# Four stores moved from SyncE's queue to GpSimd's, and one PSUM copy from ScalarE to VectorE, in an attention and feed-forward layer

## The chip, the cores and the metric

The kernel runs on all 8 cores of one Trainium2 chip, each on its own eighth of the tokens, with no traffic between them. The metric is the device time in microseconds of the slowest core; less is better.

## The reference

One layer on x of shape 16 x 4096 x 1024, float32. The attention branch and the feed-forward branch both start from the same normalised input, and both are added to x:

```python
xn = _layernorm(x, axis=-1)
x = x + _L0_attn_ref(xn, ln_g, ln_b, w_qkv, w_out) + _L0_ffn_ref(xn, w_gate, w_up, w_down)
```

The attention normalises once more, projects to a shared q/k and a v (8 heads of 64), rotates, and lets each window of 128 tokens look at itself and its two neighbours; then a softmax, the product with v and the output projection. The feed-forward branch quantises activations to 8-bit steps per token and weights to -1, 0, 1:

```python
def _act_quant(x):
    scale = 127.0 / jnp.clip(jnp.max(jnp.abs(x), axis=-1, keepdims=True), 1e-05)
    return jnp.clip(jnp.round(x * scale), -128.0, 127.0) / scale
gate = jax.nn.silu(_bitlinear(x, w_gate))          # 1024 -> 4096
return _bitlinear(gate * _bitlinear(x, w_up), w_down)   # 4096 -> 1024
```

## The kernel before

Each core has 8192 tokens, 64 tiles of 128. The program runs in stages with a barrier of all engines between A and B and between B and C.

- Ahead of A, the weights are read, quantised and written back to DRAM in bfloat16.
- Stage A, per tile: VectorE takes the two normalisations of `xb` (L570 to L622), the first of which, `xn`, is stored to `xn_buf` (L625); then comes the attention of the tile three back (`emit_attn`), whose result plus x is stored from `pasb` to `pa_buf` (L550); then the projections and rotations of the tile itself. The load of `xb` for two tiles ahead (L728) is issued last; there are six `xb` buffers.
- Stage B, per tile t: SyncE issues the load of `xnin` for tile t+1 (L845; two buffers, freed when `xqb` has been written, L814). VectorE quantises it (`emit_xq`, L786 to L814). TensorE makes eight blocks of gate and up (`pG` L857, `pU` L866, two PSUM buffers each); ScalarE applies silu (L873), VectorE multiplies into `h_sb` (L883). TensorE transposes the next tile's `xqb`, and ScalarE copies that out of PSUM. Then VectorE takes the maximum of `h_sb` (L890) and quantises it in three passes (L907, L913, L917) into the one `hq_sb` buffer, which is stored to `hq_buf` (L924).
- Stage C, per tile t: SyncE issues the loads of `hqin` and `pain` for t+1 (L983, L989; two buffers each, freed by the transposes and by `ysb`); `emit_hqT(t+1)` transposes `hqin` with 32 transposes of 128x128 into the two PSUM buffers `pT`, four to a buffer, each buffer copied into `hqTt` by ScalarE (L277 in `tp_block`) before it is used again; TensorE makes the 64 matmuls of the down projection of tile t into `pD` (L998); VectorE adds and scales into `ysb` (L1007, two buffers), which is stored (L1016).

Each engine works through its own instructions in the order in which they were emitted, and `E("sync", ...)` puts a DMA into SyncE's order: its wait holds up everything emitted after it on that engine. So in B the order on SyncE is load `xnin(t+1)`, store `hq(t)`, load `xnin(t+2)`, and in C it is load `hqin(t+1)`, load `pain(t+1)`, store `y(t)`, load `hqin(t+2)`. TensorE's order in C is transposes of t+1, down matmul of t, transposes of t+2. GpSimd has no work but four small memsets at the start and the barriers.

Waits are semaphores with counts; a buffer's next writer takes its waits from `P.wait_free`:

```python
            if t + 1 < NT:
                pr2 = (t + 1) % 2
                wl = P.wait_free(("hq_in", pr2))
                E("sync", (lambda e, t2=t + 1: e.dma_start(
                    out=hq_in[t2 % 2][:],
                    in_=hq_buf[t2 * 128:(t2 + 1) * 128, :])),
                  waits=wl, incs=[(LdHq[pr2], 16)])
```

Of the kernel before, what the change touches and what calls it, by code (L numbers as in the profile page):

```python
# [156 lines left out]
def build_nc(n_seq, wps):  # L157
# [27 lines left out]
    with st:  # L185
        P = Prog(nc, st)
        E = P.emit
# [59 lines left out]
        Tp = S("Tp"); Vev = S("Vev")  # L247
# [9 lines left out]
        Vqp = S("Vqp")  # L257

        def tp_block(in_tiles, out_slices, bank_ids, fillsem, evacsem,
                     extra_first_waits=(), evac_dtkey=None, part64=False):  # L260
            nb = len(bank_ids)
            for i, ap_in in enumerate(in_tiles):
                b = bank_ids[i // 4]
                wl = list(extra_first_waits) if i == 0 else []
                if i % 4 == 0:
                    wl += P.wait_free(("pT", b))
                dst = pT[b][0:64, (i % 4) * 128:((i % 4) + 1) * 128] if part64 \
                    else pT[b][:, (i % 4) * 128:((i % 4) + 1) * 128]
                E("tensor", (lambda e, dst=dst, ap_in=ap_in: e.transpose(  # L269
                    out=dst, in_=ap_in, identity=ident[:])),  # L270
                  waits=wl, incs=([(Tp, 1)] if i % 4 == 3 else []))
                if i % 4 == 3:
                    tp_here = Tp.n
                    out_ap, out_name = out_slices[i // 4]
                    src = pT[b][0:64, :] if part64 else pT[b][:]
                    wl2 = [(Tp, tp_here)] + P.wait_free(("ev", out_name))
                    E("scalar", (lambda e, out_ap=out_ap, src=src: e.copy(  # L277
                        out=out_ap, in_=src)),
                      waits=wl2, incs=[(Vev, 1)], writes=[out_name])
                    P.set_free(("pT", b), (Vev, Vev.n))  # L280
            return Vev.n

        for k in tabs:
            E("sync", (lambda e, d=tabs[k], s=cap[k]: e.dma_start(out=d[:], in_=s)),
              incs=[(LdC, 16)])
# [7 lines left out]
        for s0 in range(5):  # L293
            E("vector", (lambda e, v=vaug[s0]: e.memset(
                v[:].rearrange("p (h c) -> p h c", c=65)[:, :, 64:65], 1.0)),
              writes=[f"vaug{s0}"])

        for c in range(8):
# [4 lines left out]
              waits=[(Vqp, max(0, Vqp.n - 1)), (TbeC, max(0, TbeC.n - 1))],  # L303
              incs=[(qp, 16)])
            qp_t = qp.n
            for nb in range(2):
                E("tensor", (lambda e, stg=stg, c=c, nb=nb: e.matmul(
                    out=pQO[0:1, nb * 512:(nb + 1) * 512],
                    lhsT=bsbuf[:, c:c + 1], rhs=stg[:, nb * 512:(nb + 1) * 512],
                    start=(c == 0), stop=(c == 7))),  # L310
                  waits=([(qp, qp_t), (LdC, ldc_all)] if nb == 0 else []),
                  incs=([(TbeC, 1)] if nb == 1 else []))
            E("vector", (lambda e, stg=stg, c=c: e.tensor_scalar(
                out=wqkv_sb[c][:], in0=stg[:, 0:D], scalar1=gsbuf[:, c:c + 1],
                scalar2=None, op0=OP.mult)),
              waits=[(qp, qp_t), (TbeC, TbeC.n), (LdC, ldc_all)],
              incs=[(Vqp, 1)], reads=[f"wstage{c % 2}"], writes=[f"wqkv{c}"])
        E("vector", lambda e: e.tensor_copy(out=beff[:], in_=pQO[0:1, :]),
          waits=[(TbeC, 8)], incs=[(Vqp, 1)], writes=["beff"])
        for c in range(4):  # L320
# [4 lines left out]
              waits=[(Vqp, max(0, Vqp.n - 1))], incs=[(qp, 16)])  # L325
            E("vector", (lambda e, stg=stg, c=c: e.tensor_copy(
                out=wout_sb[c][:], in_=stg[:, 0:D])),
              waits=[(qp, qp.n)], incs=[(Vqp, 1)],
# [3 lines left out]
        for (wt, nch, N, qbuf, col) in ((wgT, 8, DI, wqg_buf, 0),  # L332
                                        (wuT, 8, DI, wqu_buf, 1),
                                        (wdT, 32, D, wqd_buf, 2)):
            for c in range(nch):
# [4 lines left out]
                  waits=[(Vw1, max(0, Vw1.n - 1)), (Vqp, vqp_prep)],  # L340
                  incs=[(lw, 16)])
# [9 lines left out]
              incs=[(Tw, 1)])  # L351
# [66 lines left out]
        def emit_attn(tp):  # L418
# [116 lines left out]
            for nb in range(2):  # L535
# [11 lines left out]
                op0=OP.mult, op1=OP.add)),  # L547
              waits=[(Tout, tout_h), (StPa[par], StPa[par].n)],
              incs=[(Vpa, 1)], writes=[f"pasb{par}"])
            E("sync", (lambda e, par=par, tp=tp: e.dma_start(  # L550
                out=pa_buf[tp * 128:(tp + 1) * 128, :], in_=pa_sb[par][:])),
              waits=[(Vpa, Vpa.n)], incs=[(StPa[par], 16)])
            P.set_free(("xb", tp % 6), (Vpa, Vpa.n))
# [7 lines left out]
        for t in range(NT):  # L561
# [60 lines left out]
              waits=wlx2, incs=[(Sxn2, 1)], writes=[f"xn2b{par}"])  # L622
            sxn2_t = Sxn2.n
            P.set_free(("stats", par), (Sxn2, sxn2_t))
            E("sync", (lambda e, par=par, t=t: e.dma_start(  # L625
                out=xn_buf[t * 128:(t + 1) * 128, :], in_=xn_sb[par][:])),
              waits=[(Sxn, sxn_t)], incs=[(StXn[par], 16)])
            if t >= 3:
# [209 lines left out]
        for t in range(NT):  # L838
# [49 lines left out]
            if t + 1 < NT:  # L888
# [32 lines left out]
              reads=["h_sb"], writes=["hq_sb"], incs=[(Gq, 1)])  # L921
            gq_t = Gq.n
            P.set_free(("h_sb",), (Gq, gq_t))
            E("sync", (lambda e, t=t: e.dma_start(  # L924
                out=hq_buf[t * 128:(t + 1) * 128, :], in_=hq_sb[:])),
              waits=[(Gq, gq_t)], incs=[(StHq, 16)])

# [37 lines left out]
        def emit_hqT(tt):  # L965
            par = tt % 2
            wl = [hq_loaded[tt], (LdWd, ldwd_all)] + P.wait_free(("hqT", par))
            tp_block(
                [hq_in[par][:, c * 128:(c + 1) * 128] for c in range(32)],
                [(hqT[par][:, b * 512:(b + 1) * 512], f"hqT{par}_{b}")  # L970
                 for b in range(8)],
                [0, 1, 0, 1, 0, 1, 0, 1], Tp, Vev, extra_first_waits=wl)
            vehq_at[tt] = Vev.n
            P.set_free(("hq_in", par), (Tp, Tp.n))

# [2 lines left out]
        for t in range(NT):  # L978
            par = t % 2
# [7 lines that stand above are left out]
                hq_loaded[t + 1] = (LdHq[pr2], LdHq[pr2].n)  # L987
                wl = P.wait_free(("pa_in", pr2))
                E("sync", (lambda e, t2=t + 1: e.dma_start(  # L989
                    out=pa_in[t2 % 2][:],  # L990
                    in_=pa_buf[t2 * 128:(t2 + 1) * 128, :])),
                  waits=wl, incs=[(LdPa[pr2], 16)])
                pa_loaded[t + 1] = (LdPa[pr2], LdPa[pr2].n)
                emit_hqT(t + 1)
            wl = [(Vev, vehq_at[t])] + P.wait_free(("pD", par))
            for nb in range(2):
                for k in range(32):
                    E("tensor", (lambda e, nb=nb, k=k, par=par: e.matmul(  # L998
                        out=pD[par][:, nb * 512:(nb + 1) * 512],
                        lhsT=hqT[par][:, k * 128:(k + 1) * 128],  # L1000
                        rhs=wdq[k][:, nb * 512:(nb + 1) * 512],
                        start=(k == 0), stop=(k == 31))),
                      waits=(wl if (nb == 0 and k == 0) else []),
                      incs=([(Td, 1)] if (nb == 1 and k == 31) else []))
            td_t = Td.n
            P.set_free(("hqT", par), (Td, td_t))
            E("vector", (lambda e, par=par, t=t: e.scalar_tensor_tensor(  # L1007
                out=y_sb[par][:], in0=pD[par][:], scalar=combs[:, t:t + 1],
                in1=pa_in[par][:], op0=OP.mult, op1=OP.add)),
              waits=[(Td, td_t), pa_loaded[t],  # L1010
                     (StY[par], StY[par].n)],
              incs=[(Vy, 1)], writes=[f"ysb{par}"])
            vy_t = Vy.n
            P.set_free(("pD", par), (Vy, vy_t))
            P.set_free(("pa_in", par), (Vy, vy_t))
            E("sync", (lambda e, par=par, t=t: e.dma_start(  # L1016
                out=y_out[t * 128:(t + 1) * 128, :], in_=y_sb[par][:])),
              waits=[(Vy, vy_t)], incs=[(StY[par], 16)])

# [50 lines left out]
```

How the kernel before makes its waits and increments, by code:

```python
            def body(e):  # L136
                for need_drain, wl, fn, incl in steps:
                    if need_drain:
                        e.drain()
                    for h, v in wl:
                        e.wait_ge(h, v)
                    inst = fn(e)
                    for h, k in incl:
                        inst.then_inc(h, k)
```

## Time and profile before

| | |
|---|---|
| median of 3 runs | 8474.2 us (8463.79 to 8498.38) |
| the profiled execution | 8480.3 us, its span on the slowest core (core 4) 8478.8 us |
| spans of the eight cores | 8444.2 to 8478.8 us |
| busy share of that span | TensorE 53%, VectorE 37%, ScalarE 16%, GpSimd 0% |
| bytes moved by DMA | 498.65 MB, all but 4.5 MB of it from SyncE's queue |

The profile is one execution as the hardware profiler recorded it. PE is TensorE's matmuls, PEld its weight loads, DVE VectorE, ACT ScalarE, POOL GpSimd, SP SyncE with SPq its queue. Busy shares are means over stages with different limits, so the rows below are taken from stretches of one stage. An idle time is named with what ended it. PEclk is the clock granted to TensorE as a share of its upper level. A row of windows holds start and end, length, then the busy us of PE, PEld, DVE, ACT and POOL with their instructions, PEclk, the DMA engines' mean busy share and GB/s. A row of waits holds who waited for whom, the total us, how often, and the longest. A row of a timeline holds start, us, engine, line, operation, and in brackets the idle time before it with what ended it; the ends of matmuls are modelled, so successive ones seem to overlap.

### The profile page before, as it was taken

The numbers are of one execution on the slowest core, as the hardware profiler recorded it, in microseconds if no ns is written. First come the engines' busy times: TensorE is split into PE (matmuls) and PEld (weight loads), VectorE is DVE, ScalarE is ACT, GpSimd is POOL, SyncE is SP. The second block draws the span as 40 slices with busy tenths as digits, with TensorE's granted clock in tenths as the row PEclk, the third lists the DMA queues.
The fourth block names the chain that finished last, engine by engine and source line by source line (L and its number), as shares of the span: only waits on it lengthen the run. The fifth ranks groups of instructions, "written<-read, shape, count | busy, mean of one in ns | idle before, by whom it ended". The sixth has DMA issues, their size and how long they took to land.

```text
span 8478.8 us, 70090 instructions; the slowest of 8 cores (8444.2 to 8478.8 us)
## 1 busy us (share of the span) xinstructions
PE 4479.3 (53%) x23340; PEld 2179.9 (26%) x23340; DVE 3139.2 (37%) x5025; ACT 1335.8 (16%) x2498; POOL 0.2 (0%) x4
## 2 busy tenths in 40 slices
PE   0001444444444444366666666666666566666667
PEld 0000222222222222222222223232222233333333
DVE  3443444444444444344444444444444100000000
ACT  0000222222222222211111111111111111111111
POOL 0000000000000000000000000000000000000000
PEclk6555555656565656588888888888888777777878
DMA  5542110011101100210101010101010221121121
GB/s 186 211 157 95 38 38 35 35 38 38 38 35 38 38 36 35 76 60 31 38 30 38 30 38 30 38 30 38 30 38 30 104 80 70 70 80 70 70 80 65
DMA packets 104980, 498.65 MB, mean 59 GB/s; under 512 B 12403, under 2 KB 12404, under 8 KB 80052
## 3 DMA queue, kind: packets, MB, share of 16 engines
q1 hardware_dynamic: 104628, 494.16, 16.5%
q8 instruction: 196, 3.21, 0.2%
q14 instruction: 156, 1.28, 0.1%
HBM read 301.18 MB, written 192.94 MB: 58 GB/s over the span
## 4 chain that ended last, share of the span: by engine, by line
PE 41%; DVE 26%; DMA 14%; issue 6%; ACT 6%; DVEq 4%; SPq 1%; ACTq 1%
PE pD L998 11%; PE pU L866 9%; PE pG L857 7%; DMA hqin<-hq_buf 5%; DMA xnin<-xn_buf 4%; DVEq L139 4%; PE pQO L642 3%; DVE bstA L890 3%; PE pT L269 3%; PE pQO L537 3%; DMA wstage<-wdT 2%; DVE h_sb L907 2%; DVE hq_sb L917 2%; DVE h_sb L913 2%; ACT exp L465 2%
## 5 line engine op out<-in xcount | busy, mean ns | idle before, releaser
L866 PE MATMUL pU<-wuq,xqT 128*128 128x512 bf16 x4096 | 1069.3, 408 | 921.7 <-DVE h_sb L883 807.3
L857 PE MATMUL pG<-wgq,xqT 128*128 128x512 bf16 x4096 | 1011.8, 392 | 76.5 <-ACT xqT L277 76.5
L998 PE MATMUL pD<-wdq,hqTt 128*128 128x512 bf16 x4096 | 982.7, 404 | 0.0
L866 PEld LDWEIGHTS pU<-wuq,xqT 128*128 128x128 bf16 x4096 | 411.8, 103 | 1495.6 <-issue 1087.3
L883 DVE SCALAR_TENSOR_TENSOR h_sb<-pU,bstA,gsb 128x512 f32<-128x512 f32 x512 | 384.0, 750 | 1108.0 <-PE pU L866 1093.3
L438 PE MATMUL pS<-krot,qrot 128*128 128x128 bf16 x1504 | 255.1, 281 | 971.0 <-ACT exp L465 971.0
L1007 DVE SCALAR_TENSOR_TENSOR ysb<-pD,combs,pain 128x1024 f32<-128x1024 f32 x64 | 82.2, 1284 | 1784.6 <-PE pD L998 1784.6
L873 ACT ACTIVATE gsb<-pG,bstA 128x512 f32<-128x512 f32 x512 | 351.9, 687 | 2467.1 <-PE pG L857 1203.4
L269 PE MATMUL pT<-ident,hqin 128*128 128x128 bf16 x2048 | 271.2, 301 | 637.7 <-DMA hqin<-hq_buf 569.1
L857 PEld LDWEIGHTS pG<-wgq,xqT 128*128 128x128 bf16 x4096 | 410.0, 101 | 603.5 <-issue 172.2
L998 PEld LDWEIGHTS pD<-wdq,hqTt 128*128 128x128 bf16 x4096 | 423.1, 104 | 535.0 <-issue 116.2
L277 ACT COPY hqTt<-pT 128x512 bf16<-128x512 bf16 x512 | 275.7, 587 | 1574.9 <-PE pT L269 1573.6
L438 PEld LDWEIGHTS pS<-krot,qrot 128*128 128x128 bf16 x1504 | 161.4, 125 | 1028.6 <-issue 1011.8
L269 PEld LDWEIGHTS pT<-ident,hqin 128*128 128x128 bf16 x2048 | 182.7, 129 | 740.5 <-issue 714.3
L457 DVE TENSOR_REDUCE nmax<-pS 128x1 f32<-128x384 f32 (+1 forms) x512 | 269.2, 547 | 228.9 <-PE pS L451 222.8
L465 ACT ACTIVATE exp<-pS,nmax 128x384 bf16<-128x384 f32 (+1 forms) x512 | 276.2, 573 | 448.2 <-DVE nmax L457 448.2
L642 PE MATMUL pQO<-wqkv,xn2T 128*128 128x512 bf16 x1024 | 288.5, 432 | 68.0 <-ACT xn2T L277 53.6
L890 DVE TENSOR_REDUCE bstA<-h_sb 128x1 f32<-128x4096 f32 x64 | 282.9, 4420 | 5.8
L347 PE MATMUL pS<-wsums,onescol_s 128*1 128x8 f32 (+1 forms) x6 | 0.7, 190 | 512.1 <-DVE wsums L342 512.1
L537 PE MATMUL pQO<-wout,attnT 128*128 128x512 bf16 x512 | 224.8, 618 | 52.8 <-ACT attnT L277 52.8
L520 ACT COPY expT<-pT 128x384 bf16<-128x384 bf16 (+1 forms) x512 | 234.6, 473 | 96.6 <-PE pT L512 87.5
L485 PE MATMUL pA<-vaug,expT 128*128 128x65 bf16 x1504 | 167.3, 235 | 149.2 <-ACT expT L520 148.6
(86 smaller groups left out, 3826.8 us busy)
## 6 DMA issues: line engine op xcount, KB each, us to landing
hq_buf<-hq_sb SPq DMA_DIRECT2D x64, 1024.0 KB, 4.8
hqin<-hq_buf SPq DMA_DIRECT2D x64, 1024.0 KB, 6.1
wstage<-wgT SPq DMA_DIRECT2D x16, 2048.0 KB, 9.2
wstage<-wuT SPq DMA_DIRECT2D x16, 2048.0 KB, 9.3
wstage<-wdT SPq DMA_DIRECT2D x64, 512.0 KB, 3.7
xb<-x SPq DMA_DIRECT2D x64, 512.0 KB, 4.2
xn_buf<-xn SPq DMA_DIRECT2D x64, 512.0 KB, 2.6
pa_buf<-pasb SPq DMA_DIRECT2D x64, 512.0 KB, 2.8
```

Source lines behind the costliest of these rows:

```text
L139: e.drain()
L269: E("tensor", (lambda e, dst=dst, ap_in=ap_in: e.transpose(out=dst, in_=ap_in, identity=ident[:])), waits=wl, incs=([(Tp, 1)] if i % 4 == ...
L438: ks=ks: e.matmul(out=bank[:, c * 128:(c + 1) * 128], lhsT=qrot[par4][c][:, h * 128:(h + 1) * 128], rhs=krot[ks][:, h * 128:(h + 1) * 128] ...
L465: e.activation(out=exp_sb[h][:, lo:hi], in_=bank[:, lo:hi], func=AF.Exp, bias=nmax[hp][:], scale=1.0)),
L537: E("tensor", (lambda e, nb=nb, k=k, par=par: e.matmul(out=pQO[:, nb * 512:(nb + 1) * 512], lhsT=attnT[par][:, k * 128:(k + 1) * 128], rhs ...
L642: E("tensor", (lambda e, nb=nb, k=k, par=par: e.matmul(out=pQO[:, nb * 512:(nb + 1) * 512], lhsT=xn2T[par][:, k * 128:(k + 1) * 128], rhs= ...
L857: E("tensor", (lambda e, n=n, k=k, par=par, np_=np_: e.matmul(out=pG[np_][:], lhsT=xqT[par][:, k * 128:(k + 1) * 128], rhs=wgq[k][:, n * 5 ...
L866: E("tensor", (lambda e, n=n, k=k, par=par, np_=np_: e.matmul(out=pU[np_][:], lhsT=xqT[par][:, k * 128:(k + 1) * 128], rhs=wuq[k][:, n * 5 ...
L873: E("scalar", (lambda e, np_=np_, stt=stt: e.activation(out=g_sb[np_][:], in_=pG[np_][:], func=AF.Silu, scale=stt[:, 3:4])), waits=[(Tg, t ...
L883: e.scalar_tensor_tensor(out=h_sb[:, n * 512:(n + 1) * 512], in0=pU[np_][:], scalar=stt[:, 4:5], in1=g_sb[np_][:], op0=OP.mult, op1=OP.mult)),
L890: E("vector", (lambda e, stt=stt: e.tensor_reduce(out=stt[:, 5:6], in_=h_sb[:], axis=AX.X, op=OP.max, apply_absolute_value=True)), reads=[ ...
L998: E("tensor", (lambda e, nb=nb, k=k, par=par: e.matmul(out=pD[par][:, nb * 512:(nb + 1) * 512], lhsT=hqT[par][:, k * 128:(k + 1) * 128], r ...
```

## The change

Four stores are emitted on GpSimd instead of SyncE: `pa_buf` (stage A), `xn_buf` (stage A), `hq_buf` (stage B) and `y` (stage C). They wait for the same semaphores and raise the same ones. In stage C the copies of the transposed `hqin` from PSUM to `hqTt` are made by VectorE (`tensor_copy`) instead of ScalarE (`copy`); the other users of `tp_block` keep ScalarE. No arithmetic, buffer or wait is changed otherwise.

```diff
         def tp_block(in_tiles, out_slices, bank_ids, fillsem, evacsem,
-                     extra_first_waits=(), evac_dtkey=None, part64=False):
+                     extra_first_waits=(), evac_dtkey=None, part64=False,
+                     evac_eng="scalar"):
...
-                    E("scalar", (lambda e, out_ap=out_ap, src=src: e.copy(
-                        out=out_ap, in_=src)),
-                      waits=wl2, incs=[(Vev, 1)], writes=[out_name])
+                    if evac_eng == "scalar":
+                        E("scalar", (lambda e, out_ap=out_ap, src=src: e.copy(
+                            out=out_ap, in_=src)),
+                          waits=wl2, incs=[(Vev, 1)], writes=[out_name])
+                    else:
+                        E("vector", (lambda e, out_ap=out_ap, src=src:
+                                     e.tensor_copy(out=out_ap, in_=src)),
+                          waits=wl2, incs=[(Vev, 1)], writes=[out_name])
...
-            E("sync", (lambda e, par=par, tp=tp: e.dma_start(
+            E("gpsimd", (lambda e, par=par, tp=tp: e.dma_start(
                 out=pa_buf[tp * 128:(tp + 1) * 128, :], in_=pa_sb[par][:])),
...
-            E("sync", (lambda e, par=par, t=t: e.dma_start(
+            E("gpsimd", (lambda e, par=par, t=t: e.dma_start(
                 out=xn_buf[t * 128:(t + 1) * 128, :], in_=xn_sb[par][:])),
...
-            E("sync", (lambda e, t=t: e.dma_start(
+            E("gpsimd", (lambda e, t=t: e.dma_start(
                 out=hq_buf[t * 128:(t + 1) * 128, :], in_=hq_sb[:])),
...
-                [0, 1, 0, 1, 0, 1, 0, 1], Tp, Vev, extra_first_waits=wl)
+                [0, 1, 0, 1, 0, 1, 0, 1], Tp, Vev, extra_first_waits=wl,
+                evac_eng="vector")
...
-            E("sync", (lambda e, par=par, t=t: e.dma_start(
+            E("gpsimd", (lambda e, par=par, t=t: e.dma_start(
                 out=y_out[t * 128:(t + 1) * 128, :], in_=y_sb[par][:])),
```

## Rows read from the trace of the kernel before

**Rows 1.** Windows: the steady stretches of stage B and stage C.

```profile
3700.00:6500.00 2800.00, 1839.85 (x8122) 798.28 (x8121) 1313.43 (x1378) 392.30 (x597) 0.00 (x0) 0.85 0.10 34
6700.00:8478.00 1778.00, 1197.67 (x5920) 581.52 (x5920) 79.60 (x62) 262.86 (x488) 0.00 (x0) 0.80 0.20 73
```

**Rows 2.** Waits within stage C, 6670 to 8440 us.

```profile
DVE ysb L1007 <- PE pD L998: 1684.3, 61, 29.2
...
PE pT L269 <- DMA hqin<-hq_buf: 523.1, 62, 9.3
```

**Rows 3.** Waits within stage B, 3700 to 6560 us.

```profile
PE pU L866 <- DVE h_sb L883: 792.3, 61, 13.7
DVE bstA L786 <- DMA xnin<-xn_buf: 378.7, 61, 6.8
```

**Rows 4.** Waits of SyncE's own queue, whole span.

```profile
SPq L141 <- DVE hq_sb L917: 2958.7, 64, 74.6
SPq L141 <- DVE ysb L1007: 1740.7, 64, 37.2
```

**Rows 5.** Timeline of one tile of stage C.

```profile
7400.70 1.01 PE L269 MATMUL pT<-ident,hqin 128*128 128x128 bf16 x8 [8.70 <-DMA hqin<-hq_buf]
7401.38 1.07 ACT L277 COPY hqTt<-pT 128x512 bf16<-128x512 bf16 x2 [24.60 <-PE pT L269]
...
7402.11 1.07 PE L269 MATMUL pT<-ident,hqin 128*128 128x128 bf16 x8 [0.40 <-ACT hqTt L277]
...
7405.79 14.83 PE L998 MATMUL pD<-wdq,hqTt 128*128 128x512 bf16 x64
...
7420.86 1.28 DVE L1007 SCALAR_TENSOR_TENSOR ysb<-pD,combs,pain 128x1024 f32<-128x1024 f32 x1 [27.33 <-PE pD L998]
```

**Rows 6.** Timeline of one tile's end in stage B.

```profile
5022.68 2.29 DVE L913 TENSOR_SCALAR h_sb<-h_sb 128x4096 f32<-128x4096 f32 x1
...
5025.12 2.29 DVE L917 TENSOR_SCALAR hq_sb<-h_sb 128x4096 bf16<-128x4096 f32 x1
...
5027.90 0.39 SPq L845 DMA_DIRECT2D xnin<-xn_buf  x1
5033.61 1.22 DVE L786 TENSOR_REDUCE bstA<-xnin 128x1 f32<-128x1024 f32 x1 [6.19 <-DMA xnin<-xn_buf]
...
5039.49 3.57 PE L866 MATMUL pU<-wuq,xqT 128*128 128x512 bf16 x8 [13.14 <-DVE h_sb L883]
```

**Rows 7.** DMA issues: KB each, median us from issue to landing.

```profile
hq_buf<-hq_sb SPq DMA_DIRECT2D x64, 1024.0 KB, 4.8
hqin<-hq_buf SPq DMA_DIRECT2D x64, 1024.0 KB, 6.1
```

**Rows 8.** Groups by line: busy us, mean ns, idle us before.

```profile
L998 PE MATMUL pD<-wdq,hqTt 128*128 128x512 bf16 x4096 | 982.7, 404 | 0.0
...
L277 ACT COPY hqTt<-pT 128x512 bf16<-128x512 bf16 x512 | 275.7, 587 | 1574.9 <-PE pT L269 1573.6 <-issue 0.4
...
L679 DVE COPY qkraw<-pT 64x512 bf16<-64x512 bf16 x128 | 53.4, 417 | 50.0 <-PE pT L669 40.9
...
L570 DVE BATCH_NORM_STATS2 stats<-xb 128x6 f32<-128x512 f32 x64 | 44.5, 695 | 6.4 <-DMA xb<-x 4.3
```

**Rows 9.** Windows: short stretches of stage C.

```profile
6646.00:6652.00 6.00, 4.66 (x38) 3.00 (x36) 0.00 (x0) 4.39 (x9) 0.00 (x0) 0.50 0.00 0
7407.50:7420.60 13.10, 13.10 (x61) 5.78 (x59) 0.00 (x0) 0.00 (x0) 0.00 (x0) 1.00 0.01 1
7506.50:7514.50 8.00, 0.00 (x0) 0.00 (x0) 1.28 (x1) 0.00 (x0) 0.00 (x0) 0.71 0.70 258
7535.70:7544.00 8.30, 0.00 (x0) 0.00 (x0) 1.28 (x1) 0.00 (x0) 0.00 (x0) 0.80 0.69 243
```

**Rows 10.** TensorE alone: a slow down matmul, and the last two together.

```profile
7433.88 16.13 PE L998 MATMUL pD<-wdq,hqTt 128*128 128x512 bf16 x64
...
8444.41 29.85 PE L998 MATMUL pD<-wdq,hqTt 128*128 128x512 bf16 x128
```

## The prediction

> **What bounds the kernel now.** I read the stretches of the span first [rows 1]: stage B (gate, up, quantise) and stage C (down projection) each leave TensorE idle for about a third of the time (1840 of 2800 us busy, 1198 of 1778), no other engine is near full, and the DMA engines work at 0.10 and 0.20. So both stages wait on something serial. The waits of stage C [rows 2] name it: the 62 steady tiles hold 523.1 us in which TensorE waits for `hqin`, 8.44 us each, and VectorE does nothing but wait for the down matmul. In stage B [rows 3] TensorE waits 13 us per tile for `h_sb` of the next tile, and VectorE, on whose chain that hangs, itself waits 378.7/61 = 6.21 us per tile for `xnin`. In both cases the DMA is not slow, it is issued late: SyncE's queue spends 2958.7 us behind `hq_sb` and 1740.7 us behind `ysb`, 64 times each [rows 4], because one in-order queue carries stores that wait for the end of a tile and, behind them, loads whose own buffers are long free.
>
> The timeline of one tile of C shows the chain [rows 5]: 32 transposes in four rounds of 1.41 us (7400.70 to the first down matmul at 7405.79, 5.09 us), the down matmul to 7420.62, `ysb` from 7420.86 for 1.28 us, then its store, then the load of the next `hqin`, then transposes again. The timeline of B [rows 6]: `hq_sb` ends at 5027.41, its store goes out, the load of `xnin` is issued at 5027.90, and VectorE resumes only at 5033.61; TensorE has run ahead as far as its PSUM buffers allow and waits 13.14 us.
>
> **The change part by part.**
>
> *Store of `hq` (L924) to GpSimd.* SyncE's queue in B then holds only `xnin` loads. The load for tile t+2 needs the buffer that the quantisation of tile t left, one tile earlier, so it is issued a tile ahead; with a landing of some 6 us against a period of over 40 it is there. VectorE goes from L917 to L786 with the gap that it has from L913 to L917, 5025.12 - (5022.68 + 2.29) = 0.15 us [rows 6]. Saved: 6.21 - 0.15 = 6.06 us. It lies on the path: TensorE's 13.14 us wait ends with VectorE's first `h_sb` of the next tile, so it shrinks to about 7 and is not used up. 62 tiles x 6.06 = 376 us. What is late next is VectorE's own chain (reduce, three passes over `h_sb`, quantisation), which stays. The store itself has a whole tile: `hq_sb` is written again nearly 40 us later, against a landing of 4.8 us [rows 7].
>
> *Store of `y` (L1016) to GpSimd.* SyncE in C then holds `hqin(t+1)`, `pain(t+1)`, `hqin(t+2)`, ... The load of `hqin(t+2)` still stands behind `pain(t+1)`, which waits for `ysb(t-1)`: it is issued some 1.6 us after down matmul t-1 and lands 6.1 us after its issue [rows 7], while it is wanted only after down matmul t, some 20 us on. So the 8.44 us wait goes. `ysb` waits for the store two tiles back, about 40 us earlier.
>
> *Copies of `pT` to `hqTt` (L277) from ScalarE to VectorE.* A ScalarE copy takes 587 ns; the nearest VectorE row, L679, copies 64x512 bf16 out of the same PSUM buffers in 417 ns [rows 8]. A round of eight transposes, 1.41 us, falls to 1.24. But VectorE is in order: the copies of tile t+2 stand behind `ysb(t)`, which today nothing follows. `ysb` ends 0.24 + 1.28 = 1.52 us after the down matmul, so the first copy starts at about 1.59 instead of the 0.68 us of [rows 5]. From that first copy to the next down matmul today's trace has 5.09 - 0.68 = 4.41 us; three copies on the way are 0.17 shorter, so 3.90. Down matmul to down matmul is then 1.59 + 3.90 = 5.5 us with transposes at the lower clock, and 4.6 with them at the upper one (eight transposes take 5.09 - 3 x 1.41 = 0.86 at the lower; 16 of the 32 lie on this path, so half of 1.72 less). I take 5.1, since the clock falls somewhere within this stretch (below). Had the copies stayed on ScalarE it would be about 5.3: this edit is worth nothing either way, and only frees ScalarE, which nobody waits for then.
>
> *The clock.* The down matmul takes 982.7/64 = 15.35 us on average [rows 8]. At the upper level, 2.4 GHz, 61 matmuls take 13.10 us [rows 9], so 64 take 13.7; the rest is a start at 1.2 GHz. Will it start at the upper level once the 8 us gap is gone? Two rows speak against it. At the start of C two tiles' transposes run back to back, over 10 us, and the granted clock stays 0.50: transposes at this pace did not raise it. And with TensorE idle after a down matmul the mean granted clock is 0.71 over 8.0 us or 0.80 over 8.3, so it held the upper level for 0.21/0.50 x 8.0 = 3.4 to 0.30/0.50 x 8.3 = 5.0 us and then fell [rows 9]. The new stretch between down matmuls, 5.1 us, is about as long. I leave the down matmul at 15.35 us; the bounds are 13.7 and the slow one of 16.13 [rows 10].
>
> So in C, 8.44 + 5.09 = 13.53 us between down matmuls becomes 5.1: 8.43 us x 62 = 523 us. Bounds per tile: 13.53 - 4.6 + (15.35 - 13.7) = 10.6 us (655 us) and 13.53 - 5.5 - (16.13 - 15.35) = 7.3 us (450 us).
>
> *Stores of `pa` (L550) and `xn` (L625).* Behind them on SyncE stand the loads of `xb`, but two tiles ahead; VectorE lost 4.3 us to them in all 64 tiles [rows 8]. Nothing to gain in stage A, and the stores' buffers come round two tiles later.
>
> *What a store costs on GpSimd.* No row shows a GpSimd DMA. Below it is nothing, as GpSimd has no other work and each landing has a tile of slack. Above, as far as rows go, it could hold VectorE up for as long as the same store takes to land, 4.8 us in B [rows 7], 62 x 4.8 = 298 us. I take near nothing, 0 to 1.5 us per tile for the range: after `hq_sb` VectorE's first work is a 1.22 us reduce [rows 6], in A the next pass is already issued when the store may start, and in C VectorE then only reads PSUM.
>
> The Trainium skill speaks against just this: "SBUF — State Buffer", section "SBUF: two separate sides", says that GpSimd writes a DMA's descriptors through a port pair that VectorE holds during its two-port modes, and that whoever starts first blocks the other; it advises SyncE's or ScalarE's queue for such a DMA. By it the sum would lose at most a short wait per tile in B, where the quantisation passes follow; no run here shows it yet.
>
> **Sum.** The profiled execution took 8480.3 us (span 8478.8). 8480.3 - 376 - 523 = 7581; the median shown lies 6 us below that execution, so 7575 us.
>
> **The rivals.**
>
> *The clock holds through the transposes (0.18).* For it: the 3.4 to 5.0 us above nearly reach the next matmul, and the transposes may count for something. Then the down matmul takes 13.7 us and the stretch 4.6: a further (1.65 + 0.5) x 62 = 133 us, 7440. If it holds in half the tiles, 7510. Against it: the 0.50 through 10 us of transposes.
>
> *GpSimd's stores hold VectorE up in B (0.13).* At 1.5 us per tile it costs 93 us, 7670; at the whole landing 298 us, 7870. For it: VectorE's passes are the path there. Against it: the reduce that comes first.
>
> *Only the issue time is saved (0.02).* If the loads were late for their own landing rather than for their place in the queue, moving a store would win one issue per tile, 0.39 us [rows 6] x 62 x 2 = 48 us: 8426. Against it: both waits begin when the store's producer ends [rows 4, 6]. "DMA: Bandwidth & Descriptors" of the Trainium skill, "Rules for kernel authors", says that spreading DMAs over issuing engines saves only issue time. That is the same forecast; here the trace disagrees, since what is saved is a wait for a semaphore ahead of the load.
>
> *Slower (0.03).* Denser matmuls on all eight cores could make the chip grant the lower clock within the matmul runs. At half the clock the down matmul costs 27.4 us, 12 more, x 64 = 770 us, and the 128 gate and up matmuls of a tile 128 x 0.215 = 27.5 more, some 24 beyond what already runs cold, 1540 us: 2310 in all, against 899 gained. It decides from 39% of the matmuls on; with half of them, 8730. Against it: the granted clock is 1.00 through a run of 13 us, and the last two down matmuls, 128 matmuls with no transposes between, took 29.85 us, 27.5 at the upper level plus one slow start [rows 10].
>
> **Numbers.** The forecast of 7575 has 0.64. Taking in the clock that holds in most tiles (7460) and a hold-up of about 1.5 us in B (7680), 8 in 10 lie within 7460 to 7680. About 0.5%, 42 us, is what a measurement of this kernel tells from no change. Faster 0.96, same 0.01 (a gain eaten by a mishap of just its size), slower 0.03.
>
> **What the profile after would show.** Right: no wait of L786 for `xnin` and none of L269 for `hqin` but the first; a period of `hq_sb` shorter by 6 us and of `ysb` near 20.5; SyncE's waits gone from `hq_sb`; TensorE's wait for `h_sb` near 7 us; copies at L277's new form near 420 ns with the first one right behind `ysb`; stage A unchanged. Wrong: L805 to L814 or L619 longer than now (the port), a down matmul far from 15.35 us (the clock), `hqin` still waited for, or a GpSimd store landing tens of us late.

## The result, and the profile after

The changed kernel took 7598.8 us (median of 8 runs, 7590.4 to 7629.8) against 8497.6 us of the kernel before (8 runs): ratio 0.8952, 95% interval 0.8935 to 0.8968. The forecast was 7575 us, a ratio of 0.894 to the 8474.2 us it started from, with 7460 to 7680 as the range. The profiled execution took 7596.6 us, its span on the slowest core (core 7) 7595.0 us, so the span is 884 us shorter; the forecast took off 899. In some executions of these kernels, the one before among them, cores are granted a lower clock and take longer, and one such execution of the last kernel below (6786.5 us) is left out of its median.

The waits of the changed kernel over the whole span (total us, times, longest), against [rows 2, 3]:

```profile
POOL hq_buf L930 <- DVE hq_sb L923: 2644.4, 64, 106.7
...
PE pU L872 <- DVE h_sb L889: 416.6, 63, 6.9
...
PE pT L270 <- DVE hqTt L284: 124.0, 195, 1.7
...
DVE bstA L792 <- DMA xnin<-xn_buf: 57.0, 1, 57.0
...
PE pT L270 <- DMA hqin<-hq_buf: 51.6, 1, 51.6
```

`xnin` and `hqin` are waited for once each, at the start of their stages; before it was in every tile. TensorE's wait for `h_sb` has halved. The wait for `hq_sb` has not vanished, it has moved to GpSimd, where nothing stands behind it that anybody needs soon. SyncE's queue, against [rows 4], now waits for the buffers of its loads:

```profile
SPq L141 <- DVE xqb L820: 2470.0, 62, 45.0
SPq L141 <- DVE ysb L1014: 1215.9, 62, 20.5
```

One tile's end in stage B (timeline: start, us, engine; in brackets the idle time before), against [rows 6]:

```profile
5018.12 2.29 DVE L923 TENSOR_SCALAR hq_sb<-h_sb 128x4096 bf16<-128x4096 f32 x1
5020.33 1.21 DVE L792 TENSOR_REDUCE bstA<-xnin 128x1 f32<-128x1024 f32 x1
5020.94 0.53 POOL L930 DMA_DIRECT2D hq_buf<-hq_sb  x1 [40.31 <-DVE hq_sb L923]
...
5025.47 0.32 SPq L851 DMA_DIRECT2D xnin<-xn_buf  x1
...
5026.20 3.57 PE L872 MATMUL pU<-wuq,xqT 128*128 128x512 bf16 x8 [6.86 <-DVE h_sb L889]
```

VectorE goes from `hq_sb` to the reduce with no gap, the next load of `xnin` goes out as soon as `xqb` is written, a whole tile early, and TensorE's wait is 6.86 us where it was 13.14. One tile of stage C, against [rows 5]:

```profile
6999.92 1.28 DVE L1014 SCALAR_TENSOR_TENSOR ysb<-pD,combs,pain 128x1024 f32<-128x1024 f32 x1 [15.20 <-PE pD L1005]
6999.93 0.61 PE L270 MATMUL pT<-ident,hqin 128*128 128x128 bf16 x8 [0.26 <-PE pD L1005]
...
7001.36 0.76 DVE L284 COPY hqTt<-pT 128x512 bf16<-128x512 bf16 x2 [0.16 <-issue]
...
7001.76 0.53 POOL L1023 DMA_DIRECT2D y<-ysb  x1 [19.81 <-DVE ysb L1014]
...
7001.93 0.72 PE L270 MATMUL pT<-ident,hqin 128*128 128x128 bf16 x8 [1.40 <-DVE hqTt L284]
...
7002.99 0.71 PE L270 MATMUL pT<-ident,hqin 128*128 128x128 bf16 x8 [0.34 <-DVE hqTt L284]
...
7004.68 15.58 PE L1005 MATMUL pD<-wdq,hqTt 128*128 128x512 bf16 x64
```

The transposes start 0.26 us after the down matmul. But the copies stand behind `ysb`, as the prediction said, and TensorE pauses 1.40 us after its first eight transposes. Groups by line, against [rows 8], and the DMA issues, against [rows 7]:

```profile
L1005 PE MATMUL pD<-wdq,hqTt 128*128 128x512 bf16 x4096 | 991.0, 407 | 0.0
...
L284 DVE COPY hqTt<-pT 128x512 bf16<-128x512 bf16 x512 | 199.5, 421 | 107.9 <-PE pT L270 99.4 <-issue 5.5
```

```profile
hq_buf<-hq_sb POOLq DMA_DIRECT2D x64, 1024.0 KB, 4.2
hqin<-hq_buf SPq DMA_DIRECT2D x64, 1024.0 KB, 7.5
...
y<-ysb POOLq DMA_DIRECT2D x64, 512.0 KB, 8.3
```

The `y` store and the load of `hqin` now go out together (7001.76 us, and 7001.68 on SyncE) and land later each, 8.3 us where the store took 2.9 and 7.5 where the load took 6.1; nobody waits for them.

**Where the 884 us went.** For the stages, the first and the last start of one line over its 64 tiles, before and then after:

```profile
L917 DVE TENSOR_SCALAR hq_sb<-h_sb x64: 2293/2294/2296, 3668.5 to 6606.7; 128x4096 bf16<-128x4096 f32 x64
...
L1007 DVE SCALAR_TENSOR_TENSOR ysb<-pD,combs,pain x64: 1283/1284/1285, 6668.5 to 8474.5; 128x1024 f32<-128x1024 f32 x64
```

```profile
L923 DVE TENSOR_SCALAR hq_sb<-h_sb x64: 2293/2294/2296, 3668.7 to 6239.9; 128x4096 bf16<-128x4096 f32 x64
...
L1014 DVE SCALAR_TENSOR_TENSOR ysb<-pD,combs,pain x64: 1283/1284/1287, 6304.7 to 7587.1; 128x1024 f32<-128x1024 f32 x64
```

Stage B went from 2938.2 to 2571.2 us: 367 us, 5.83 per tile. Stage C went from 1806.0 to 1282.4: 524 us. Stage A ends where it did (3668.5 and 3668.7 are the first tile of B). The two stages won 891; 7 us were lost again between B and C (64.8 us where it was 61.8) and behind the last `ysb` (7.9 where it was 4.3).

### The profile page after: what moved, and what is told of

It reads as the page before. It is cut to its first block, busy times and chain, and to the rows that moved or that the text cites. A ratio compares the mean times of both kernels' runs of the same rounds, so it can differ in the third digit from the quotient of the medians.

```text
span 7595.0 us, 70180 instructions; the slowest of 8 cores (7564.7 to 7595.0 us)
## 1 busy us (share of the span) xinstructions
PE 4428.4 (58%) x23340; PEld 2133.0 (28%) x23340; DVE 3330.4 (44%) x5537; ACT 1059.6 (14%) x1986; POOL 136.3 (2%) x260
## 4 chain that ended last, share of the span: by engine, by line
PE 45%; DVE 27%; DVEq 7%; issue 7%; DMA 7%; ACT 5%; SPq 1%; ACTq 1%; POOLq 0%
PE pD L1005 13%; PE pU L872 10%; PE pG L863 8%; DVEq L139 7%; PE pQO L648 4%; DVE bstA L896 4%; PE pQO L543 3%; DMA wstage<-wdT 2%; PE pT L270 2%; DVE h_sb L913 2%; DVE h_sb L919 2%; ACT exp L471 2%; DVE nmax L463 2%; DMA wstage<-wgT 2%; DMA wstage<-wuT 2%
## 5 line engine op out<-in xcount | busy, mean ns | idle before, releaser
L872 PE MATMUL pU<-wuq,xqT 128*128 128x512 bf16 x4096 | 1072.2, 409 | 531.1 <-DVE h_sb L889 416.6
L863 PE MATMUL pG<-wgq,xqT 128*128 128x512 bf16 x4096 | 1032.8, 398 | 76.4 <-ACT xqT L279 76.4
L863 PEld LDWEIGHTS pG<-wgq,xqT 128*128 128x128 bf16 x4096 | 416.6, 103 | 621.7 <-issue 203.8
L270 PE MATMUL pT<-ident,hqin 128*128 128x128 bf16 x2048 | 188.2, 228 | 191.8 <-DVE hqTt L284 124.0
L284 DVE COPY hqTt<-pT 128x512 bf16<-128x512 bf16 x512 | 199.5, 421 | 107.9 <-PE pT L270 99.4
L518 PE MATMUL pT<-ident,exp 128*128 128x128 bf16 x1504 | 241.3, 309 | 0.0
```

Of the source, the lines that this page charges most:

```text
L863: E("tensor", (lambda e, n=n, k=k, par=par, np_=np_: e.matmul(out=pG[np_][:], lhsT=xqT[par][:, k * 128:(k + 1) * 128], rhs=wgq[k][:, n * 5 ...
L872: E("tensor", (lambda e, n=n, k=k, par=par, np_=np_: e.matmul(out=pU[np_][:], lhsT=xqT[par][:, k * 128:(k + 1) * 128], rhs=wuq[k][:, n * 5 ...
```

## The experiments

Baselines of the kernel before, taken beside each group of runs, lay between 8477.7 and 8491.7 us. The groups ran on different chips, so between groups the ratios compare best. Below, "the stretch" is the time from the end of one down matmul to the start of the next, worked out as (first to last `ysb`, less 63 down matmuls of mean length) / 62, as the last tile has no stretch. It was (1806.0 - 63 x 15.35)/62 = 13.5 us before and is (1282.4 - 63 x 15.48)/62 = 4.95 us after.

**The two stores one by one.** Only the `hq` store on GpSimd:

```diff
-            E("sync", (lambda e, t=t: e.dma_start(
+            E("gpsimd", (lambda e, t=t: e.dma_start(
                 out=hq_buf[...], in_=hq_sb[:])),
```

> Only the store of hq moves to GpSimd; everything else as in the kernel before. Theory (the load of xnin is late because it stands behind that store): VectorE's wait for xnin of 6.2 us per tile goes, the period of hq_sb falls from 46.6 to about 40.8 us, stage C keeps its 28.9 us: about 365 us less than before, near 8130. Rival (the gains of the two stages hang together, since GpSimd's queue as such speeds the DMA up): stage C changes too, or B gains clearly less than 365.

Measured: 8116.6 us (2 runs), ratio 0.956 (0.952 to 0.960), 361 us less where 365 were expected. `xnin` is waited for once (58.4 us, at the start), while `hqin` is still waited for in 63 tiles (581.0 us), and stage C took 1808.3 us. Then only the `y` store on GpSimd, the copies still on ScalarE:

```diff
-            E("sync", (lambda e, par=par, t=t: e.dma_start(
+            E("gpsimd", (lambda e, par=par, t=t: e.dma_start(
                 out=y_out[...], in_=y_sb[par][:])),
```

> Only the store of y moves to GpSimd; the copies out of PSUM stay on ScalarE. Theory: the wait for hqin of 8.44 us per tile goes, period of ysb from 28.9 to about 20, stage B unchanged: 510 to 560 us less than before, 7930 to 7980. Rival (part of the gain of stage C comes from the faster copies on VectorE): clearly less than 500 us.

Measured: 7902.8 us (2 runs), ratio 0.931 (0.927 to 0.935), 575 us less: over the 510 to 560 expected, and more than the 524 that stage C won with the copies moved as well. Stage B took 2932.9 us, so the stages are independent, and the moved copies are not part of C's gain; they take from it.

**Only the stores of stage A.** The same edit at `pa_buf` and `xn_buf` alone.

> Only the stores of pa and xn in stage A on GpSimd. Theory: nothing waits behind them, no difference (within 0.3%). Rival (GpSimd's descriptor work holds VectorE up in stage A, or frees the load of xb): over 30 us more, or less.

Measured: 8483.6 us (10 runs), ratio 1.0006 (0.9972 to 1.0040). No difference, as forecast.

**Order or engine?** Nothing on GpSimd, copies on ScalarE; on SyncE each load is emitted ahead of the store (`load_xn` and `load_hq` issue the loads of L845 and L983, which leave the head of the loop from the third tile on; their definitions are left out here):

```diff
+            if t + 2 < NT:
+                load_xn(t + 2)
             E("sync", (lambda e, t=t: e.dma_start(
                 out=hq_buf[...], in_=hq_sb[:])),
...
+            if t + 2 < NT:
+                load_hq(t + 2)
             E("sync", (lambda e, par=par, t=t: e.dma_start(
                 out=y_out[...], in_=y_sb[par][:])),
```

> No DMA on GpSimd and copies on ScalarE as in the kernel before; on SyncE the load of xnin for tile t+2 is emitted ahead of the store of hq(t), and the load of hqin for t+2 ahead of the store of y(t). Theory (the whole gain is the order in one queue): the same time as with the four stores on GpSimd and the copies on ScalarE, 7541 within 30 us, ratio to before 0.89. Rival (GpSimd's own queue is needed, for parallel issue or transfer): between 7700 and 8478.

Measured: 7542.3 us (4 runs), ratio 0.8888 (0.8863 to 0.8913). The comparison partner is the run with all four stores on GpSimd and the copies on ScalarE:

```diff
-                evac_eng="vector")
```

> All four stores on GpSimd, copies back on ScalarE. Theory: behind ysb the copies on VectorE start 1.68 us after the down matmul, on ScalarE about 0.75 us after it, and that outweighs the shorter copy: the stretch between down matmuls falls from 5.0 to about 4.4 us, 20 to 40 us less than the changed kernel in all. Rival (the prediction's reckoning, and that of a shorter copy): no difference to 15 us more.

Measured: 7540.9 us (4 runs), ratio 0.8897 (0.8860 to 0.8934); the changed kernel on the same chip, expected and measured:

> The changed kernel itself beside the others on one chip: ratio to before 0.895. It is there to set the run with the copies on ScalarE against it.

7594.6 us, ratio 0.8945 (0.8922 to 0.8969). So 7542 with one queue in the right order and 7541 with two queues (ratios 0.8888 and 0.8897, their intervals overlapping): the engine that issues the stores is worth nothing that these runs can tell, the order is worth all of it. With the copies on ScalarE the gains of the two stores alone, 361 and 575 us, add up to the 937 us of both. And the copies on VectorE cost 54 us, more than the 20 to 40 expected.

**Why the copies cost.** With the copies on ScalarE, one tile of C and two down matmuls further back, from TensorE's timeline:

```profile
7005.95 0.61 PE L270 MATMUL pT<-ident,hqin 128*128 128x128 bf16 x8 [0.26 <-PE pD L1004]
7006.43 4.69 ACT L279 COPY hqTt<-pT 128x512 bf16<-128x512 bf16 x8 [15.54 <-PE pT L270]
...
7007.16 0.87 PE L270 MATMUL pT<-ident,hqin 128*128 128x128 bf16 x8 [0.60 <-ACT hqTt L279]
```

```profile
6734.40 15.50 PE L1004 MATMUL pD<-wdq,hqTt 128*128 128x512 bf16 x64
...
6754.47 13.98 PE L1004 MATMUL pD<-wdq,hqTt 128*128 128x512 bf16 x64
```

```profile
L1004 PE MATMUL pD<-wdq,hqTt 128*128 128x512 bf16 x4096 | 954.7, 396 | 0.0
```

The first copy starts 0.74 us after the down matmul (1.69 on VectorE) and TensorE pauses 0.60 instead of 1.40 us. The stretch is (1233.3 - 63 x 14.92)/62 = 4.73 us against 4.95, 14 us in all. The larger part is in the down matmul: 954.7/64 = 14.92 us against 15.48, 35 us in all, since in 16 of the 64 tiles it starts at the upper clock and takes 13.98 us; the expectation had left the down matmul out and looked for a stretch of 4.4 us. Together the two are 49 of the 54 us. In the changed kernel nearly every down matmul starts at the lower clock. Windows of the tile shown above, its stretch and the start of its down matmul (start and end, length, busy us of PE, PEld, DVE, ACT, POOL, granted clock, DMA):

```profile
6999.70:7004.30 4.60, 2.29 (x28) 1.66 (x28) 3.55 (x7) 0.00 (x0) 0.53 (x1) 1.00 0.41 130
7004.70:7007.70 3.00, 3.00 (x10) 1.07 (x9) 0.69 (x2) 0.00 (x0) 0.00 (x0) 0.50 0.85 296
```

The transposes run at the upper level, and the clock falls within 0.4 us of the down matmul's start. Two more runs part the copy itself from its place. First the copies on VectorE with all stores on SyncE, so that the transposes start when `ysb` is long done:

> All stores on SyncE as before, only the copies out of PSUM on VectorE. Here the transposes start 8.4 us after the down matmul, when ysb is long done, so the shorter copy is all that is left of the edit: three rounds 0.17 us shorter each, 0.5 us per tile, 25 to 35 us less than before (0.996). Rival (VectorE's copies cost in themselves, apart from ysb ahead of them): no difference or more time.

Measured: 8403.3 us (4 runs), ratio 0.9908 (0.9877 to 0.9939), 75 to 85 us less and so over twice what was expected. The stretch lost 0.34 us, and the down matmul 0.83:

```profile
L1005 PE MATMUL pD<-wdq,hqTt 128*128 128x512 bf16 x4096 | 929.0, 389 | 0.0
```

929.0/64 = 14.52 us against 15.35. The rounds of transposes are 1.26 us apart there (7424.53 and 7425.79 in the timeline) where they were 1.41, and the down matmul behind them is at the upper clock sooner: the one that starts at 7427.86 is granted 1.00 from 7428.7 on, where the one of [rows 5], which starts at 7405.79, has 1.00 from 7407.5 on [rows 9]. The copy on VectorE is good by itself. Then the changed kernel with `ysb(t)` emitted behind the copies of tile t+2:

```diff
+                emit_hqT(t + 1)
+            if t >= 1:
+                emit_y(t - 1)
+            if t + 1 < NT:
...
-                emit_hqT(t + 1)
...
-            E("vector", (lambda e, par=par, t=t: e.scalar_tensor_tensor(
-                out=y_sb[par][:], in0=pD[par][:], scalar=combs[:, t:t + 1],
...
+            td_at[t] = td_t
+        emit_y(NT - 1)
```

(`emit_y(t)` is `ysb(t)` and its store; the load of `pain` for t+1 now stands behind `ysb(t-1)` and the transposes.)

> The changed kernel, copies on VectorE, but ysb(t) and its store are emitted behind the copies of tile t+2 instead of ahead of them. Theory (what the copies' move costs is only that they stand behind ysb, which leaves TensorE idle for 1.4 us after the first eight transposes): the first copy starts at about 0.75 us, rounds take 1.06 us, the stretch falls to 4.0 to 4.3 us, and the down matmul starts at the upper clock more often: 50 to 140 us less than the changed kernel, under the 7541 of the copies on ScalarE. Rival (VectorE's copies are bad for the stretch whatever stands ahead of them): within 25 us of the changed kernel's 7595.

Measured: 7454.5 us (4 runs), ratio 0.8784 (0.8738 to 0.8830), 140 us less than the changed kernel. Its timeline, groups and a window of stage C:

```profile
6807.39 0.61 PE L270 MATMUL pT<-ident,hqin 128*128 128x128 bf16 x8 [0.26 <-PE pD L1026]
6807.88 0.76 DVE L284 COPY hqTt<-pT 128x512 bf16<-128x512 bf16 x2 [12.84 <-PE pT L270]
6808.45 0.71 PE L270 MATMUL pT<-ident,hqin 128*128 128x128 bf16 x8 [0.45 <-DVE hqTt L284]
...
6811.12 13.98 PE L1026 MATMUL pD<-wdq,hqTt 128*128 128x512 bf16 x64
6811.73 1.28 DVE L988 SCALAR_TENSOR_TENSOR ysb<-pD,combs,pain 128x1024 f32<-128x1024 f32 x1
```

```profile
L1026 PE MATMUL pD<-wdq,hqTt 128*128 128x512 bf16 x4096 | 897.1, 380 | 0.0
```

```profile
6400.00:7400.00 1000.00, 921.33 (x5314) 448.44 (x5312) 233.01 (x495) 0.00 (x0) 29.51 (x56) 1.00 0.36 118
```

The stretch is 6811.12 - (6807.39 - 0.26) = 3.99 us in this tile, the down matmul 897.1/64 = 14.02 us on average, and the granted clock is 1.00 over 1000 us, where a window of the changed kernel has 0.92:

```profile
6400.00:7500.00 1100.00, 979.01 (x5159) 460.51 (x5158) 234.97 (x486) 0.00 (x0) 28.70 (x54) 0.92 0.32 103
```

So what the moved copies cost was their place behind `ysb`, and most of it is paid in the clock: of a tile's gain 0.96 us are in the stretch and 1.46 in the down matmul.

**Do GpSimd's DMAs hold VectorE up?** Six more stores per tile of B:

```diff
               waits=[(Gq, gq_t)], incs=[(StHq, 16)])
+            for j in range(6):
+                E("gpsimd", (lambda e, t=t, j=j: e.dma_start(
+                    out=sc_buf[t * 128:(t + 1) * 128, j * 256:(j + 1) * 256],
+                    in_=hq_sb[:, j * 256:(j + 1) * 256])),
+                  waits=[(Gq, gq_t)], incs=[(StHq, 16)])
```

> The changed kernel with six more GpSimd stores per tile in stage B, each of 256 columns of hq_sb (64 KB) into a scratch tensor that nothing reads, right behind the store of hq: GpSimd is then at work for some 7 x 0.6 us while VectorE makes its quantisation passes of xnin. Theory (a GpSimd DMA costs VectorE nothing): passes at 753, 694, 694 ns as before, time within 0.3% of the changed kernel, ratio 0.895. Rival (a pass of VectorE and GpSimd's descriptor work block each other, the rule of the Trainium skill's page SBUF, State Buffer): the passes, or the gaps ahead of them, grow by 0.5 us or more per tile, over 35 us in all; or GpSimd's issues grow while the passes run.

Measured: 7600.1 us (5 runs), ratio 0.8952 (0.8928 to 0.8975): the same as the changed kernel. Timeline of core 0:

```profile
5031.14 0.54 POOL L931 DMA_DIRECT2D hq_buf<-hq_sb  x1 [36.51 <-DVE hq_sb L924]
5031.67 4.22 POOL L935 DMA_DIRECT2D sc_buf<-hq_sb  x6
...
5032.88 0.75 DVE L812 TENSOR_SCALAR xnin<-xnin,bstA 128x1024 f32<-128x1024 f32 x1
5033.71 0.69 DVE L816 TENSOR_SCALAR xnin<-xnin 128x1024 f32<-128x1024 f32 x1
5034.55 0.69 DVE L821 TENSOR_SCALAR xqb<-xnin 128x1024 bf16<-128x1024 f32 x1
```

GpSimd issues from 5031.14 to 5035.89, across all three passes, and they take 0.75, 0.69 and 0.69 us, what they take in the kernel before. The extra issues by stretches (how many; shortest, median and longest in ns; first and last start): the two of this tile that end ahead of the first pass, the three that run beside passes, and the six of the last tile, behind which no pass follows:

```profile
L935 POOL DMA_DIRECT2D sc_buf<-hq_sb x2: 537/537/537, 5031.7 to 5032.2; - x2
L935 POOL DMA_DIRECT2D sc_buf<-hq_sb x3: 782/847/1025, 5032.7 to 5034.5; - x3
L935 POOL DMA_DIRECT2D sc_buf<-hq_sb x6: 537/537/540, 6212.4 to 6215.0; - x6
```

The same issue takes 537 to 540 ns without a pass beside it and 782 to 1025 ns with one. So GpSimd waits for VectorE and VectorE does not wait for GpSimd: the second half of the rival came, at no cost in time. In the changed kernel an `hq` store has one issue per tile, which is over (5020.94 + 0.53 = 5021.47) before the passes start, at 5023.03.

**What is left, taken away.** First the stretch: the rounds of transposes of tile t+1 are spread through the down matmul of tile t (stores on GpSimd, copies on ScalarE).

```diff
-                emit_hqT(t + 1)
...
+                    if (nb * 32 + k) % 7 == 6 and nb * 32 + k < 56 and t + 1 < NT:
+                        hqT_round(t + 1, (nb * 32 + k) // 7)
```

> Four stores on GpSimd, copies on ScalarE, and the eight rounds of transposes of tile t+1 emitted one after every seventh matmul of the down matmul of tile t. Theory (what is left between down matmuls is 4.8 us of rounds of transposes that wait for copies, and the fall of the clock in them): both go; a tile takes 13.75 us of matmuls and 2 to 3.5 us of transposes, 16 to 17 instead of 19.7 us, 170 to 230 us less than with the transposes in one piece (7541), near 7340, and the granted clock in stage C is 1.00. Rival (denser matmuls on eight cores make the chip grant less): clock below 0.95 in stage C and less than 100 us gained.

Measured: 7319.8 us (2 runs, 7291 and 7348), ratio 0.8605 (0.8535 to 0.8676). In the profiled execution, the one of 7348, a tile of C takes (7277.5 - 6296.4)/63 = 15.57 us on core 2 at a granted clock of 1.00 over 800 us (6400 to 7200); on cores 4 and 5 the clock is 0.93 over the same window, and on core 5 a tile takes 16.46 us. Then VectorE's chain in B: the quantisation of `xnin` goes between the `h_sb` instructions.

```diff
-                emit_xq(t + 1)
...
+                if t + 1 < NT and n in (2, 4):
+                    emit_xq(t + 1, part=(n - 2) // 2)
```

> As the run with the spread transposes, and in stage B the quantisation of xnin for tile t+1 is emitted between the h_sb instructions of tile t (statistics after the third block, passes after the fifth) instead of ahead of the first. Theory (VectorE's chain from the last h_sb of a tile to the first of the next is what TensorE waits for, 6.6 us): the chain loses 5 us, the period falls from 40.8 to 34 to 35.5 us, 330 to 430 us less, near 6950. Rival (VectorE is then late within the blocks): under 200 us gained.

Measured: 6866.7 us (2 runs), ratio 0.807 (0.802 to 0.813), 453 us less than the run before it and 425 less than the faster of its two executions; the period of `hq_sb` is (5810.7 - 3658.0)/63 = 34.2 us. Last, the maximum of `h_sb` by blocks:

```diff
+                E("vector", (lambda e, n=n, stt=stt: e.tensor_reduce(
+                    out=stt[:, 8 + n:9 + n], in_=h_sb[:, n * 512:(n + 1) * 512],
+                    axis=AX.X, op=OP.max, apply_absolute_value=True)),
...
-                out=stt[:, 5:6], in_=h_sb[:], axis=AX.X, op=OP.max,
-                apply_absolute_value=True)),
+                out=stt[:, 5:6], in_=stt[:, 8:16], axis=AX.X, op=OP.max)),
```

> As the run before this one, and the maximum of h_sb is taken per block of 512 behind each h_sb instruction, with one short reduce at the end, instead of one reduce of 4096 columns (4.42 us). Theory: the chain loses another 3.5 us, of which TensorE still waited for about 3: period 31 to 32.5 us, 120 to 220 us less again, near 6770. Rival: VectorE's extra instructions within the blocks delay pU and the gain is under 60 us.

Measured: 6647.7 us (3 runs), ratio 0.783 (0.777 to 0.789), 219 us less again, a period of (5578.0 - 3662.8)/63 = 30.4 us in B. TensorE now fills C and 93% of B, at the upper clock; windows of B and C:

```profile
4000.00:5500.00 1500.00, 1401.11 (x6711) 636.92 (x6710) 1130.99 (x1533) 324.06 (x493) 26.57 (x50) 1.00 0.14 53
6000.00:6600.00 600.00, 600.00 (x3692) 309.48 (x3690) 50.07 (x39) 179.90 (x308) 20.73 (x39) 1.00 0.41 135
```

It is the version that beats both kernels, 12.5% under the changed kernel.

## Why the prediction was right, step by step

- **The store of `hq`: right.** Forecast 376 us, measured 367 in the changed kernel and 361 alone. VectorE's wait went whole: TensorE's wait for `h_sb` fell by (807.3 - 416.6)/63 = 6.2 us per tile. Of that 0.37 us were given back, since gate and up matmuls took 2105.0 us where they had taken 2081.1, (2105.0 - 2081.1)/64; by the traces' clock they are at the lower level for 5.3 us of a tile where it was 4.6. The rows of before and of after:

```profile
L866 PE MATMUL pU<-wuq,xqT 128*128 128x512 bf16 x4096 | 1069.3, 408 | 921.7 <-DVE h_sb L883 807.3 <-DVE h_sb L907 114.4
L857 PE MATMUL pG<-wgq,xqT 128*128 128x512 bf16 x4096 | 1011.8, 392 | 76.5 <-ACT xqT L277 76.5
```

```profile
L872 PE MATMUL pU<-wuq,xqT 128*128 128x512 bf16 x4096 | 1072.2, 409 | 531.1 <-DVE h_sb L889 416.6 <-DVE h_sb L913 114.5
L863 PE MATMUL pG<-wgq,xqT 128*128 128x512 bf16 x4096 | 1032.8, 398 | 76.4 <-ACT xqT L279 76.4
```

- **The store of `y`: the wait right, the size by luck.** The wait for `hqin` went whole, and the forecast of 523 us for stage C met a measured 524. But the 523 is for the store and the copies together. Taken apart, the prediction's stretch of 5.3 us with the copies on ScalarE makes (13.53 - 5.3) x 62 = 510 us for the store alone, where stage C won 1806.0 - 1232.7 = 573; and the 0.2 us for the copies makes 12 us won, where 49 were lost. The two errors cancel. So do two smaller ones: the stretch came to 4.95 us against 5.1, the down matmul to 15.48 us against 15.35. The load of `hqin` lands later than before and is still early.
- **The copies on VectorE: wrong.** "Had the copies stayed on ScalarE it would be about 5.3: this edit is worth nothing either way" failed: it is 4.73, and the edit costs 54 us. The step had priced the stretch with ScalarE at the lower clock while it took the one with VectorE partly at the upper. And it counted only the stretch: the length of the down matmul was held the same in both cases. That the copies stand behind `ysb` was seen, with nearly the right time (1.59 us forecast, 1.69 measured); what it does to the clock was not.
- **The clock: the down matmul right, for a weaker reason than was given.** The down matmul stayed near 15.35 us, and the rival in which the clock holds into it did not come. But the prediction let the clock fall somewhere within the stretch and took the stretch half way between 4.6 us at the upper level and 5.5 at the lower. In the tile of the windows above the clock is 1.00 through the transposes and 0.50 from the start of the down matmul, so the stretch of 4.95 us is one at the upper level, longer than the 4.6 reckoned for it. And the argument from the start of C, that transposes did not raise the clock, went too far: with rounds 1.26 us apart the down matmul was faster by 0.83 us, though the transposes themselves still ran at 0.50 (7423.3 to 7427.8 us in that run). In the runs with other orders that rival did come, in 16 of 64 tiles (ScalarE) and in nearly all (`ysb` behind the copies).
- **GpSimd's cost: right.** Near nothing, also with seven issues per tile, since it is GpSimd that waits, 0.2 to 0.5 us per issue beside a pass, and that costs no time here. The Trainium skill's "SBUF — State Buffer", section "SBUF: two separate sides", says that whichever of the two starts first blocks the other. The trace agrees where a pass holds up an issue, 782 to 1025 ns where it takes 537 alone; that an issue holds up a pass, no run here shows.
- **Only the issue time: right to reject, but the page is not contradicted.** The prediction said that the trace disagrees with "DMA: Bandwidth & Descriptors" of the Trainium skill, section "Rules for kernel authors", by which spreading DMAs over issuing engines saves only issue time. With the order mended on SyncE alone the time is the same as with two engines, 7542 and 7541 us. So the page's rule holds here; what the change bought with a second queue was order.
- **Slower: rejected rightly for this change.** With TensorE busy all the time the granted clock was still 1.00 in the windows of the last run. It is not ruled out for denser kernels: 0.93 on cores 4 and 5 in the run with the spread transposes. The working had a slip: beyond what already runs cold, half the clock would cost the gate and up matmuls 27.5 - (2081.1/64 - 27.5) = 22.5 us per tile, not 24; nothing hangs on it.
- **Stage A: right**, ratio 1.0006.

## What to carry to other kernels

Look at an engine's queue for a load behind a store that waits for the end of a tile: the loss is the wait for that store's producer plus the load's whole landing, once per tile, and emitting the load ahead of the store mends it as well as another engine does. When work moves to another engine, ask what stands ahead of it there at the moment that counts; here 1.3 us of `ysb` took back more than a copy 0.17 us faster could give. And price what a pause of TensorE does to the clock of the matmuls behind it together with the pause itself.

## What the runs showed that was not expected

- The clock at which the down matmul starts depended on small differences in the stretch before it: 13.98 us where the stretch is 3.99 us with pauses up to 0.45 us (granted clock 1.00 over 1000 us), 14.92 on average at 4.73 us with a pause of 0.60, 15.48 at 4.95 us with a pause of 1.40. Whether the length or the pauses decide, these runs don't say.
- A store goes out later from GpSimd: 0.53 us after its producer's end, and issuing takes 0.53 us (5018.12 + 2.29 to 5020.94); the load that followed the store on SyncE before was issued 0.49 us after that same producer, with the store in between [rows 6].
- The copy alone on VectorE won 75 to 85 us where its shorter time explains 21 (0.34 x 62); the rest came from the clock of the matmuls behind it.
